# One transformer layer on one core: each half of the second feed-forward product in one step, no bank kept between steps

## The chip, the cores and the metric

One core of a Trainium2 chip runs the kernel. The metric is the device time of one execution in microseconds, the median of several runs.

## The reference

The input x has 4096 tokens of 256 values. The layer is attention with 16 heads of width 16, whose keys and values come from a strided convolution of the normalised input (2048 of them), and then a feed-forward part with hidden size 1024, whose weights are made ternary and rescaled.

```python
x = x + attn(layernorm(x), q_w, q_b, k_w, k_b, v_w, v_b, conv_w, conv_b, out_w, out_b)
h = bitlinear(layernorm(x), w_fc) + gate * (layernorm(x) @ v.T @ fast_b.T @ u.T)
r = relu(h)
x = x + bitlinear(r * r, w_proj)
```

The change concerns `bitlinear(r * r, w_proj)`, the second product: 1024 hidden values down to 256.

## The kernel before

**Blocks and steps.** The tokens are tiled in 8 chunks of 512. For each chunk the 16 heads are taken in 4 groups of 4, which gives 32 blocks (`NB`). A block goes through the 2048 keys in 16 steps (`KT`), so the main loop has 512 steps. Block b, step kt is written (b, kt).

In a step, for each of the four heads, TensorE makes a 128x512 tile of scores (`score_tile`, L466), ACT takes its exponential into a ring of eight tiles in SBUF (`exponentials`, L1038), and TensorE multiplies the tiles of the step before by the values (`times_v`, L485) into one PSUM bank reserved for that. In the first and the last step of a block these products have full width and aren't split in two pieces. Between the scores, TensorE also makes the scores from which the row maxima of the next block are found (`max_scores`, L445), in two double banks named wide, each reduced by DVE (`reduce_max`, L770); a step has two such units. These units end at step 11 of block 30.

**Banks.** PSUM has eight banks. Four are the two wide ones, one belongs to the values' product, and three (`RING_BANKS`) are lent to everything else: score tiles, and the results of all the work that is woven in. In the last block the four wide banks are lent too (`LATE_BANKS`). `BankTable.lend` gives each use the bank whose newest use is oldest. TensorE then waits, in `lend` (L357), until the bank's previous user has been read: `s_exp` for a score tile, `s_emptied` for others. With `keep=True` a bank is withheld from all other uses until `release`.

**The tail of a chunk.** When the four blocks of chunk c are done, the rest of its layer is woven into the next four blocks as segments, one at a time, at the end of the steps 3, 5, 7, 9, 11 and 15 (`STAGE_KT`) of each block, beginning at step 3 of the first. In a step with a segment TensorE does its scores, then the segment, then the last piece of the values' product. The 21 segments are: 0 and 1 transposes of the attention's result, 2 and 3 the output projection, 4 nothing on TensorE, 5 and 6 transposes of the normalised rows, 7 to 14 the first feed-forward product (`widen`, L565, six matmuls each, then squared and split into two parts by POOL), 15 to 18 the second product (`narrow`, L574), 19 and 20 the transposes back (`turn_back`, L586), whose bank DVE adds to the rows (`add_rows`, L855) and which SP stores (L1475).

The second product has two halves of 128 output columns; each adds up 16 matmuls (8 hidden tiles, 2 parts) in one bank. Segments 15 and 16 hold eight of these each for the first half, at steps 9 and 11 of the third of the four blocks; segments 17 and 18 those of the second half, at step 15 of the third and step 3 of the fourth block. From 15 to 16, and from 17 to 18, the bank is kept. ACT scales the result into SBUF (`scale_result`, L1105) in segments 16 and 18.

Every engine walks the same list `segments`, in the order of its own program. In a step, DVE does its reductions first, then what a segment has for it; ACT does the four exponentials first; SP issues the placing of the next block's maxima at step 13, four small DMAs (`place_max`, L1434), before a segment of that or a later step. The next chunk's rows are loaded (`load_x1`, L1470) in its segment 0, when the stores of the chunk before are done. Chunk 7 has its tail after the loop, written out separately.

Of the kernel before, what the change touches and what calls it, by code (L numbers as in the profile page):

```python
# [21 lines left out]
class BankTable:  # L22
# [11 lines left out]
    def lend(self, key, keep=False):  # L34
        bank = min((i for i in self.banks if i not in self.kept),
                   key=lambda i: (self.age(i), self.banks.index(i)))
        k = self.count.get(bank, 0)
        if key[0] != "s":
            self.count[bank] = k + 1
        self.at[key] = (bank, k)  # L40
        self.before[key] = self.newest.get(bank, (None, None))[0]
        self.newest[bank] = (key, len(self.at))
        if keep:
            self.kept.add(bank)
# [10 lines left out]
def build_layer(nc, x, q_wT, q_b, k_wT, k_b, v_wT, v_b, conv_w, conv_b, o_wT, o_b,  # L55
# [7 lines left out]
    FT = F // P  # L63
# [31 lines left out]
    with ExitStack() as ctx:  # L95
# [145 lines left out]
        table = BankTable(RING_BANKS)  # L241
# [8 lines left out]
            table.lend(key)  # L250

        WEIGHT_SEGS = 2 + FT + KC * 7
        TAIL_SEGS = 21
        LATE_LAG = 3
        STAGE_KT = (3, 5, 7, 9, 11, 15)
        QUERY_KT = (1, 4, 7, 10)
# [2 lines left out]
        def weight_uses(i):  # L259
            if i == 0:  # L260
                return [("low",)]
            if 2 <= i < 2 + FT:
                return [("w1", i - 2)]
            if i >= 2 + FT:
                c, j = divmod(i - 2 - FT, 7)
                return {3: [("w2t", c, 0)], 6: [("w2t", c, 1)]}.get(j, [])
            return []

        def tail_uses(c, i):
            if i < 2:  # L270
                return [("ta", c, i)]
            if i < 4:
                return [("o", c, i - 2)]
            if i in (5, 6):
                return [("tx", c, i - 5)]
            if 7 <= i < 7 + FT:
                return [("h", c, i - 7)]
            if i in (15, 17):
                return [("n", c, (i - 15) // 2)]
            return [("back", c, i - 19)] if i >= 19 else []  # L280

        def free_of(c, i):

            return ("n", c, (i - 15) // 2) if c >= 0 and i in (16, 18) else None

# [3 lines left out]
        for b in range(NB):  # L291
            for kt in (WEIGHT_KT if b < NG else STAGE_KT):
                now = []
                if kt == 3 and b >= NG and b % NG == 0:
                    now, pending = pending, [(b // NG - 1, i) for i in range(TAIL_SEGS)]
                segments[b, kt] = now + pending[:1]
# [14 lines left out]
        for b in range(NB):  # L311
            if b == NB - 1:
                table.banks.extend(LATE_BANKS)
            for kt in range(KT):
                for g in range(G):
                    table.lend(("s", (b * KT + kt) * G + g))
                if kt == KT - LEAD + 1 and b + 1 < NB:
                    table.lend(("place", b + 1))
                if (b, kt) in query_at:
                    table.lend(("q", query_at[b, kt]))  # L320
                if kt == 2 and b > 0:
                    table.lend(("div", b - 1))
                for c, i in segments.get((b, kt), ()):
                    for key in (tail_uses(c, i) if c >= 0 else weight_uses(i)):
                        table.lend(key, keep=key[0] == "n")
                    if free_of(c, i):
                        table.release(free_of(c, i))
        for key in [("div", NB - 1)] + [(what, LAST, h) for what in ("ta", "o", "tx") for h in range(2)]:
            table.lend(key)
        for f in range(FT):  # L330
# [24 lines left out]
        def tensor(e):  # L355

            def lend(key):  # L357

                i, k = USE[key]
                old = table.before[key]  # L360
                if old is None:
                    if i in LATE_BANKS:
                        e.wait_ge(s_max, len(UNITS))
                elif old[0] == "s":
                    e.wait_ge(s_exp, old[1] + 1)
                else:
                    e.wait_ge(s_emptied[i], USE[old][1] + 1)
                return i, banks[i]

            def emptied(key):  # L370
                i, k = USE[key]
                e.wait_ge(s_emptied[i], k + 1)
# [159 lines left out]
            def turn_attn(c, h, at_bank):  # L532
                emptied(("div", NG * (c + 1) - 1))
                turn(("ta", c, h), attn, h, at_bank)
# [12 lines left out]
            def turn_x2(c, h):  # L547
                key = ("tx", c, h)
                at_bank = lend(key)
                e.wait_ge(s_rows2, QT * c + HT * (h + 1))  # L550
                turn(key, x2, h, at_bank)
# [17 lines left out]
            def narrow(c, k, units):  # L569

                i = USE["n", c, k][0]
                for f in units:
                    for j in range(HALVES):
                        ins = e.matmul(banks[i], w2[:, f, k * P:(k + 1) * P], hidden[:, j, f, :],  # L574
                                       start=(f == 0 and j == 0), stop=(f == FT - 1 and j == HALVES - 1))
                if units[-1] == FT - 1:
                    ins.then_inc(s_filled[i], 1)

            def turn_back(c, h):
                i, bank = lend(("back", c, h))  # L580
                for k in range(KC):
                    emptied(("n", c, k))
                for j in range(HT):
                    q = HT * h + j
                    for k in range(KC):
                        ins = e.transpose(bank[:, j * C + k * P:j * C + (k + 1) * P], yT[:, k, q * P:(q + 1) * P],  # L586
                                          ident[:, :])
                ins.then_inc(s_filled[i], 1)

            def segment(c, i):  # L590
                if c < 0:
                    weights(i)
                elif i < 2:
                    turn_attn(c, i, lend(("ta", c, i)))
                elif i < 4:
                    project(c, i - 2, lend(("o", c, i - 2)))
                elif i in (5, 6):
                    turn_x2(c, i - 5)
                elif 7 <= i < 7 + FT:
                    widen(c, i - 7)  # L600
                elif i in (15, 17):
                    lend(("n", c, (i - 15) // 2))
                    if i == 15:
                        e.wait_ge(s_hidden, 3 * FT * (c + 1))
                        if c == 0:
                            emptied(("w2t", KC - 1, 1))
                    narrow(c, (i - 15) // 2, range(FT // 2))
                elif i in (16, 18):
                    narrow(c, (i - 15) // 2, range(FT // 2, FT))
                elif i >= 19:  # L610
                    turn_back(c, i - 19)

            early = 0
            turn_half(0, 0)
# [92 lines left out]
        def vector(e):  # L707
# [144 lines left out]
            def add_rows(c, h):  # L852
                i, bank = filled(("back", c, h))
                tiles = x1[:, HT * h:HT * (h + 1), :]
                e.tensor_tensor(tiles, bank.rearrange("p (t c) -> p t c", t=HT), tiles, ALU.add) \  # L855
                    .then_inc(s_emptied[i], 1)

            def segment(c, i):
                if c < 0:
                    weights(i)  # L860
                elif i in (2, 3):
                    project(c, i - 2)
                elif i >= 19:
                    add_rows(c, i - 19)

            def normalise_late(h):
                e.wait_ge(s_norm, 4 * (norm_group(LAST, h) + 1))
# [78 lines left out]
        def scalar(e):  # L946
# [154 lines left out]
            def scale_result(c, k):  # L1101
                i, bank = filled(("n", c, k))
                if c == 0 and k == 0:
                    e.wait_ge(s_scales, 4 * (FT + KC))
                e.activation(yT[:, k, :], bank, ACT.Identity, bias=0.0, scale=wstats[:, k, 0:1]) \  # L1105
                    .then_inc(s_emptied[i], 1)

            def segment(c, i):
                if c < 0:
                    weights(i)  # L1110
                elif i < 2:
                    turn_attn(c, i)
                elif i in (5, 6):
                    turn_x2(c, i - 5)
                elif 7 <= i < 7 + FT:
                    widen(c, i - 7)
                elif i in (16, 18):
                    scale_result(c, (i - 15) // 2)

            normalise_slice(0)  # L1120
            turn_slice(0)
# [260 lines left out]
        def sync(e):  # L1382
# [89 lines left out]
            def store(c, h):  # L1472
                i, k = USE["back", c, h]
                e.wait_ge(s_emptied[i], k + 1)
                e.dma_start(rows(out, c)[:, HT * h:HT * (h + 1), :], x1[:, HT * h:HT * (h + 1), :]).then_inc(s_store, 16)  # L1475

            def segment(c, i):
                if c < 0:
                    weights(i)
                elif i == 0:  # L1480
                    load_x1(c)
                elif i >= 19:
                    store(c, i - 19)

            load_slice(0)
            for dst, src in ((ident[:, :], ident_f), (cw[:, :, :], contraction(conv_w)), (cb[:, :], conv_b),
# [95 lines left out]
```

## Time and profile before

| | |
|---|---|
| median of 3 runs | 1713.96 us (1713.62 to 1719.68 us) |
| the profiled execution | 1714.91 us, span 1713.1 us |
| TensorE matmuls | 1647.3 us busy, 96% of the span |
| DVE | 1360.0 us, 79% |
| ACT | 1265.8 us, 74% |
| POOL | 393.3 us, 23% |
| granted TensorE clock, mean | 0.986 |

A busy time is the union of an engine's instructions; matmuls overlap in the pipe, so TensorE at 96% isn't at its peak rate. The span goes from the first to the last instruction. The steps of the loop are regular, and can be cut out of the trace by the start of each step's first score matmul.

### The profile page before, as it was taken

Reading aid. Unit: us, or ns where it says so; the run is one execution under the profiler, and the core shown is the slowest. Engines: PE = TensorE matmul, PEld = TensorE weight load, DVE = VectorE, ACT = ScalarE, POOL = GpSimd, SP = SyncE. Lnnn points to the kernel's source line nnn. Section 1 sums busy time; section 2 is a strip of 40 time slices with the busy share of each in tenths; the row PEclk is TensorE's granted clock in tenths of the full one; section 3 lists DMA queues with packets and bytes.
Section 4 is the critical chain, followed back from the end, with each engine's and each line's share of the span. In section 5 each row is a group of like instructions: output and inputs, shape, how many; then the busy total and the mean of one; then the engine's idle time right before and its main releaser. Section 6 shows DMA issues by size and latency. Waiting matters only on the chain. (4 is left out here: it accounts for less than half of the span.)

```text
span 1713.1 us, 35991 instructions
## 1 busy us (share of the span) xinstructions
PE 1647.3 (96%) x13330; PEld 696.8 (41%) x13330; DVE 1360.0 (79%) x1387; ACT 1265.8 (74%) x2333; POOL 393.3 (23%) x503
## 2 busy tenths in 40 slices
PE   5999999999999999999999999999999999999986
PEld 3534333344434444344434444344434444344435
DVE  7778787988789877997789887997789877997504
ACT  6457676877777777877777776877777876877781
POOL 7344313023201330023201330023201230023203
PEclk9989899999999999999999999999999999999998
DMA  6521121201001010201001010201001010200000
GB/s 185 104 56 51 50 68 38 45 2 20 2 14 32 2 20 8 39 2 20 2 14 32 2 20 2 45 2 20 2 14 32 2 20 2 45 2 2 2 25 13
DMA packets 32587, 45.29 MB, mean 26 GB/s; under 512 B 4340, under 2 KB 19076, under 8 KB 32404
## 3 DMA queue, kind: packets, MB, share of 16 engines
q1 hardware_dynamic: 32416, 43.00, 11.0%
q8 instruction: 109, 1.79, 0.5%
q14 instruction: 62, 0.51, 0.1%
HBM read 27.68 MB, written 14.68 MB: 25 GB/s over the span
## 5 line engine op out<-in xcount | busy, mean ns | idle before, releaser
L770 DVE TENSOR_REDUCE maxes<-wide 128x2 f32<-128x1024 f32 x1024 | 1236.0, 1224 | 228.3 <-PE wide L445 227.3
L1038 ACT ACTIVATE ring<-bank 128x512 f32<-128x512 f32 x2011 | 1087.8, 596 | 270.2 <-PE bank L466 187.0
L445 PE MATMUL wide<-keys,queries 48*128 48x512 f32 x2048 | 748.0, 452 | 13.4 <-DVE maxes L770 12.9
L466 PE MATMUL bank<-queries,keys 50*128 50x512 f32 x2011 | 748.5, 450 | 12.0 <-ACT ring L1038 9.3
L485 PE MATMUL bank<-ring,values 128*17 128x256 f32 (+1 forms) x7680 | 630.9, 401 | 3.5 <-ACT ring L1038 2.7
L466 PEld LDWEIGHTS bank<-queries,keys 50*128 50x128 f32 x2011 | 309.4, 186 | 473.8 <-ACT ring L1038 319.8
L445 PEld LDWEIGHTS wide<-keys,queries 48*128 48x128 f32 x2048 | 302.8, 186 | 34.0 <-issue 33.3
L485 PEld LDWEIGHTS bank<-ring,values 128*17 128x17 f32 x7680 | 127.3, 95 | 326.4 <-issue 237.1
L1233 POOL TENSOR_SCALAR mparts<-maxs 128x16 fp32r<-128x16 f32 x32 | 7.1, 221 | 499.7 <-DVE maxs L778 480.3
L1311 POOL TENSOR_TENSOR relu<-relu 128x512 f32<-128x512 f32 x56 | 58.3, 1042 | 251.2 <-ACT relu L1093 250.9
L1315 POOL TENSOR_TENSOR hidden<-relu,hidden 128x512 fp32r<-128x512 f32 x56 | 72.1, 1287 | 4.7
L574 PE MATMUL bank<-hidden,w 128*128 128x512 f32 x240 | 64.7, 408 | 0.0
L1093 ACT ACTIVATE relu<-bank 128x512 f32<-128x512 f32 x56 | 33.5, 598 | 41.3 <-PE bank L565 41.3
L1279 POOL TENSOR_TENSOR x<-x,ob_all 128x1024 f32<-128x1024 f32 x8 | 19.0, 2376 | 159.6 <-DMA x<-x 159.6
L574 PEld LDWEIGHTS bank<-hidden,w 128*128 128x128 f32 x240 | 42.9, 188 | 17.0 <-ACT ring L1038 5.0
L565 PE MATMUL bank<-xT_hi,w_hi 128*128 128x512 f32 x116 | 41.9, 442 | 0.0
L1178 POOL TENSOR_SCALAR rstd<-meanvar 128x2 f32<-128x2 f32 (+1 forms) x20 | 4.9, 244 | 153.1 <-DVE meanvar L720 149.5
L1302 POOL TENSOR_SCALAR xT_hi<-attnT 128x512 fp32r<-128x512 f32 x14 | 8.7, 620 | 132.2 <-ACT attnT L1065 132.2
L565 PE MATMUL bank<-xT_hi,w_lo 128*128 128x512 f32 x116 | 36.4, 395 | 0.0
L565 PE MATMUL bank<-xT_lo,w_hi 128*128 128x512 f32 x116 | 36.3, 393 | 0.0
L1313 POOL TENSOR_SCALAR hidden<-relu 128x512 fp32r<-128x512 f32 x56 | 34.8, 621 | 4.9
L423 PE MATMUL bank<-xnT,qw 128*128 128x512 f32 x64 | 33.4, 647 | 0.0
(146 smaller groups left out, 891.7 us busy)
## 6 DMA issues: line engine op xcount, KB each, us to landing
queries<-q_parts SPq DMA_DIRECT2D x96, 128.0 KB, 4.1
q_parts<-xT_lo SPq DMA_DIRECT2D x30, 256.0 KB, 2.0
x<-x SPq DMA_DIRECT2D x8, 512.0 KB, 5.8
out<-x SPq DMA_DIRECT2D x16, 256.0 KB, 2.2
keys<-k_parts SPq DMA_DIRECT2D x24, 128.0 KB, 4.4
ring<-x SPq DMA_DIRECT2D x2, 1024.0 KB, 6.5
x_slice<-x SPq DMA_DIRECT2D x2, 1024.0 KB, 11.2
queries<-mrows SPq DMA_DIRECT2D x128, 4.0 KB
```

The lines of the kernel that those rows point to most:

```text
L423: ins = e.matmul(bank, qw[:, k, hc * P:(hc + 1) * P], xnT[:, k, 1 + c * CH:1 + (c + 1) * CH], start=(k == 0), stop=(k == KC - 1))
L445: ins = e.matmul(bank[:, half * BANK:(half + 1) * BANK], queries[rows, b % SLOTS, gp, q * P:(q + 1) * P], keys[rows, b % NG * GP + gp, at ...
L466: e.matmul(bank, keys[rows, b % NG * GP + g // 2, kt * P:(kt + 1) * P], queries[rows, b % SLOTS, g // 2, :]).then_inc(s_score, 1)
L485: ins = e.matmul(pv_bank[32 * g:32 * g + VW, cols], values[:, kt, b % NG * G + g, :], probs[(G * step + g) % RING][:, cols], start=(kt == ...
L565: ins = e.matmul(bank, w[:, k, at], xT[:, k, :], start=(n == 0 and k == 0), stop=(n == 2 and k == KC - 1))
L574: ins = e.matmul(banks[i], w2[:, f, k * P:(k + 1) * P], hidden[:, j, f, :], start=(f == 0 and j == 0), stop=(f == FT - 1 and j == HALVES - 1))
L770: e.tensor_reduce(maxes[:, b % 2, q, 2 * gp:2 * gp + 2, at], wide[n % 2][:, :].rearrange("p (j n) -> p j n", j=2), AX_X, ALU.max) \
L1038: e.activation(probs[n % RING], banks[USE["s", n][0]], ACT.Exp).then_inc(s_exp, 1)
L1093: e.activation(relu[:, :], bank, ACT.Relu).then_inc(s_emptied[i], 1)
L1311: e.tensor_tensor(buf, buf, buf, ALU.mult).then_inc(s_hidden, 1)
L1313: e.tensor_scalar(hidden[:, 0, f, :], buf, 1.0, 1.0, ALU.mult, ALU.mult).then_inc(s_hidden, 1)
L1315: e.tensor_tensor(hidden[:, 1, f, :], buf, hidden[:, 0, f, :].bitcast(F32), ALU.subtract) \
```

## The change

The second product has two segments instead of four, 15 and 16, each with the sixteen matmuls of one half; `scale_result` follows in the same segment. No bank is kept: the half's bank is lent, filled and emptied in one step. The transposes back are segments 17 and 18 instead of 19 and 20. So, of a chunk's four blocks:

| step | before | after |
|---|---|---|
| third block, 9 | first half, matmuls 1 to 8 | first half, all 16 |
| third block, 11 | first half, 9 to 16 | second half, all 16 |
| third block, 15 | second half, 1 to 8 | transposes back 0, addition, store |
| fourth block, 3 | second half, 9 to 16 | transposes back 1, addition, store |
| fourth block, 5 and 7 | transposes back 0 and 1, additions, stores | nothing |

```diff
--- before.py
+++ after.py
@@ -250,7 +250,7 @@
             table.lend(key)
 
         WEIGHT_SEGS = 2 + FT + KC * 7
-        TAIL_SEGS = 21
+        TAIL_SEGS = 19
         LATE_LAG = 3
         STAGE_KT = (3, 5, 7, 9, 11, 15)
         QUERY_KT = (1, 4, 7, 10)
@@ -275,13 +275,9 @@
                 return [("tx", c, i - 5)]
             if 7 <= i < 7 + FT:
                 return [("h", c, i - 7)]
-            if i in (15, 17):
-                return [("n", c, (i - 15) // 2)]
-            return [("back", c, i - 19)] if i >= 19 else []
-
-        def free_of(c, i):
-
-            return ("n", c, (i - 15) // 2) if c >= 0 and i in (16, 18) else None
+            if i in (15, 16):
+                return [("n", c, i - 15)]
+            return [("back", c, i - 17)] if i >= 17 else []
 
 
 
@@ -322,9 +318,7 @@
                     table.lend(("div", b - 1))
                 for c, i in segments.get((b, kt), ()):
                     for key in (tail_uses(c, i) if c >= 0 else weight_uses(i)):
-                        table.lend(key, keep=key[0] == "n")
-                    if free_of(c, i):
-                        table.release(free_of(c, i))
+                        table.lend(key)
         for key in [("div", NB - 1)] + [(what, LAST, h) for what in ("ta", "o", "tx") for h in range(2)]:
             table.lend(key)
         for f in range(FT):
@@ -598,17 +592,15 @@
                     turn_x2(c, i - 5)
                 elif 7 <= i < 7 + FT:
                     widen(c, i - 7)
-                elif i in (15, 17):
-                    lend(("n", c, (i - 15) // 2))
+                elif i in (15, 16):
+                    lend(("n", c, i - 15))
                     if i == 15:
                         e.wait_ge(s_hidden, 3 * FT * (c + 1))
                         if c == 0:
                             emptied(("w2t", KC - 1, 1))
-                    narrow(c, (i - 15) // 2, range(FT // 2))
-                elif i in (16, 18):
-                    narrow(c, (i - 15) // 2, range(FT // 2, FT))
-                elif i >= 19:
-                    turn_back(c, i - 19)
+                    narrow(c, i - 15, range(FT))
+                elif i >= 17:
+                    turn_back(c, i - 17)
 
             early = 0
             turn_half(0, 0)
@@ -860,8 +852,8 @@
                     weights(i)
                 elif i in (2, 3):
                     project(c, i - 2)
-                elif i >= 19:
-                    add_rows(c, i - 19)
+                elif i >= 17:
+                    add_rows(c, i - 17)
 
             def normalise_late(h):
                 e.wait_ge(s_norm, 4 * (norm_group(LAST, h) + 1))
@@ -1114,8 +1106,8 @@
                     turn_x2(c, i - 5)
                 elif 7 <= i < 7 + FT:
                     widen(c, i - 7)
-                elif i in (16, 18):
-                    scale_result(c, (i - 15) // 2)
+                elif i in (15, 16):
+                    scale_result(c, i - 15)
 
             normalise_slice(0)
             turn_slice(0)
@@ -1479,8 +1471,8 @@
                     weights(i)
                 elif i == 0:
                     load_x1(c)
-                elif i >= 19:
-                    store(c, i - 19)
+                elif i >= 17:
+                    store(c, i - 17)
 
             load_slice(0)
             for dst, src in ((ident[:, :], ident_f), (cw[:, :, :], contraction(conv_w)), (cb[:, :], conv_b),
```

## Rows read from the trace of the kernel before

**Rows 1.** The page's costliest groups: busy, mean ns of one, idle before.
```profile
L770 DVE TENSOR_REDUCE maxes<-wide 128x2 f32<-128x1024 f32 x1024 | 1236.0, 1224 | 228.3 <-PE wide L445 227.3
L1038 ACT ACTIVATE ring<-bank 128x512 f32<-128x512 f32 x2011 | 1087.8, 596 | 270.2 <-PE bank L466 187.0
```

**Rows 2.** Steps 8 to 12 and 15, block 14: window, length, PE, PEld, DVE, ACT, POOL busy.
```profile
828.68:831.12 2.44, 2.44 (x28) 0.86 (x25) 1.64 (x2) 1.93 (x5) 2.04 (x3) 1.00 0.00 0
831.12:835.63 4.51, 4.51 (x36) 2.29 (x33) 3.25 (x3) 2.57 (x5) 0.91 (x1) 1.00 0.00 0
835.63:838.28 2.66, 2.66 (x28) 0.96 (x25) 1.64 (x2) 1.98 (x4) 0.00 (x0) 1.00 0.00 0
838.28:843.01 4.72, 4.72 (x36) 2.45 (x33) 3.48 (x4) 2.81 (x6) 0.46 (x2) 1.00 0.01 3
843.01:845.45 2.44, 2.44 (x28) 0.86 (x25) 1.63 (x2) 2.01 (x5) 0.00 (x0) 1.00 0.00 0
850.89:855.36 4.47, 4.47 (x36) 2.29 (x33) 3.24 (x3) 2.58 (x5) 0.00 (x0) 1.00 0.01 2
```

**Rows 3.** Timeline of TensorE in block 5: matmuls of a first-product segment.
```profile
402.89 0.63 PE L565 MATMUL bank<-xT_hi,w_lo 128*128 128x512 f32 x2
403.36 0.62 PE L565 MATMUL bank<-xT_lo,w_hi 128*128 128x512 f32 x2
```

**Rows 4.** Timeline, block 14: start, length; scores of steps 8 and 10.
```profile
829.90 0.49 PE L466 MATMUL bank<-queries,keys 50*128 50x512 f32 x1
...
830.24 0.40 PE L466 MATMUL bank<-queries,keys 50*128 50x512 f32 x1
...
836.86 0.50 PE L466 MATMUL bank<-queries,keys 50*128 50x512 f32 x1
...
837.30 0.50 PE L466 MATMUL bank<-queries,keys 50*128 50x512 f32 x1
```

**Rows 5.** Busy time in steps 0, 1, 2, 3 and 5 of block 15.
```profile
855.36:858.45 3.08, 2.64 (x20) 0.87 (x17) 2.08 (x2) 2.17 (x4) 0.00 (x0) 1.00 0.00 0
858.45:861.62 3.18, 2.64 (x20) 0.87 (x17) 2.45 (x3) 2.66 (x5) 0.00 (x0) 1.00 0.00 0
861.62:865.16 3.54, 3.31 (x32) 1.38 (x29) 2.91 (x4) 2.17 (x4) 0.00 (x0) 1.00 0.02 5
865.16:870.03 4.87, 4.77 (x36) 2.44 (x33) 2.95 (x4) 2.72 (x5) 0.00 (x0) 1.00 0.01 2
872.52:875.55 3.03, 3.03 (x32) 1.28 (x29) 3.03 (x3) 2.56 (x5) 0.00 (x0) 1.00 0.00 0
```

**Rows 6.** Busy time in steps 0, 1 and 2 of block 13.
```profile
754.13:756.74 2.60, 2.39 (x20) 0.86 (x17) 2.01 (x3) 2.35 (x5) 1.90 (x2) 1.00 0.00 0
756.74:759.43 2.69, 2.59 (x20) 0.99 (x17) 2.46 (x3) 2.55 (x5) 0.00 (x0) 1.00 0.00 0
759.43:762.46 3.04, 3.04 (x32) 1.28 (x29) 2.69 (x3) 2.18 (x5) 0.00 (x0) 1.00 0.00 0
```

**Rows 7.** Waits of TensorE, 855.3 to 870 us: total us, times, longest.
```profile
PE bank L466 <- ACT ring L1038: 1.0, 2, 0.5
```

**Rows 8.** Instructions of L855: ns min/median/max, first and last start.
```profile
L855 DVE TENSOR_TENSOR x<-bank,x x14: 681/681/692, 488.8 to 1709.3; 128x512 f32<-128x512 f32 x14
```

**Rows 9.** Timeline of DVE around the end of block 14.
```profile
849.26 4.87 DVE L770 TENSOR_REDUCE maxes<-wide 128x2 f32<-128x1024 f32 x4 [0.57 <-PE wide L445]
```

**Rows 10.** Busy time, block 30 step 15, block 31 steps 3, 5, 6, 9.
```profile
1623.89:1628.18 4.29, 4.29 (x32) 2.20 (x29) 0.00 (x0) 2.57 (x5) 0.00 (x0) 1.00 0.03 7
1635.41:1639.44 4.03, 4.03 (x32) 2.06 (x29) 0.27 (x1) 2.57 (x6) 0.00 (x0) 1.00 0.00 0
1641.41:1644.24 2.83, 2.64 (x28) 1.06 (x25) 0.45 (x1) 2.66 (x6) 0.00 (x0) 1.00 0.00 0
1644.24:1646.21 1.98, 1.98 (x24) 0.64 (x21) 0.24 (x1) 1.48 (x4) 0.00 (x0) 1.00 0.40 131
1651.01:1653.23 2.22, 2.04 (x24) 0.64 (x21) 0.00 (x0) 2.08 (x5) 0.00 (x0) 1.00 0.07 24
```

## Prediction

> **What bounds the kernel now.** I read the page's busy shares first, then the costliest groups, then the busy time of each engine step by step (cut at the first score matmul of each step), and last the waits and the timeline of the steps around the second product. TensorE has the largest share of the span in the table above, and DVE and ACT are not far behind: per step DVE makes two reductions of 1224 ns (2.45 us) and ACT four exponentials of 596 ns, but both groups show idle time ahead of them, ended by TensorE [rows 1]. A step with no segment takes 2.44 us, and TensorE is busy for all of it; a segment comes on top of that [rows 2]. So in the loop time is TensorE's: what a step costs is 2.44 us plus its segment, plus what TensorE loses to a missing bank.
>
> I call step kt of the chunk's third block (2, kt), of its fourth (3, kt). Chunk 2's tail lies in blocks 12 to 15: the third is 14, the fourth 15. Its product shows two things.
>
> First, half a product is a segment of eight matmuls and costs 4.51 - 2.44 = 2.07 us [rows 2]. Matmuls of the same 128x512 shape start 0.235 us apart (0.47 us for two) inside a group [rows 3]; eight make 1.88 us, so 0.19 us per segment is entry and exit.
>
> Secondly, the steps in which a bank is kept are long though they hold the same work. (2, 10) takes 2.66 us against 2.44 us [rows 2]; in it the last two scores start 0.44 us apart (836.86, 837.30) where they otherwise start 0.34 us apart (829.90, 830.24), since with two banks left the next score needs the exponential of the one before last [rows 4]. (2, 11) takes 4.72 us where (2, 9) takes 4.51 us for the same matmuls [rows 2]. (3, 0), (3, 1), (3, 2) take 3.08, 3.18 and 3.54 us [rows 5] against 2.60, 2.69 and 3.04 us in block 13, where no bank is kept [rows 6]. (3, 3) takes 4.87 us against the 4.51 us of (2, 9) [rows 2, 5]. In (3, 0) TensorE is even idle (2.64 us busy of 3.08 us), and the waits of this stretch name what for: L466 on ACT, twice, 1.0 us in all [rows 5, 7].
>
> **The change part by part.** *Merged segments.* A step with all sixteen matmuls of one half costs 2.44 + 0.19 + 16 x 0.235 = 6.39 us. (2, 9) goes from 4.51 to 6.39 us: +1.88. (2, 11), where the second output half now lies, goes from 4.72 to 6.39 us: +1.67 (the kept bank's price is gone from it). (2, 10) falls to 2.44 us: -0.22.
>
> *What this burst does to the others.* ACT and DVE run dry during it; `scale_result` is now behind the exponentials of the burst's own step and ACT holds its next exponentials until the sixteenth matmul is done, but the scores those need stand behind the same burst in TensorE's program. The nearest row is the step after the eight matmuls of (2, 11), where `scale_result` is in the same place: (2, 12) takes 2.44 us [rows 2]. I take 0. No row has 3.95 us of matmuls in one segment, so the other end is a wait after each burst as long as the largest that a missing bank gives here, 0.5 us [rows 7]: 14 x 0.5 = 7.0 us.
>
> *Moved segments.* The product of the second half leaves (2, 15) and (3, 3); `turn_back` comes there from (3, 5) and (3, 7). Such a segment of transposes costs 3.03 - 2.44 = 0.59 us [rows 2, 5]. (2, 15): 4.47 to 3.03 us, -1.44. (3, 3): 4.87 to 3.03 us, -1.84. (3, 5) and (3, 7) fall from 3.03 to 2.44 us: -1.18 together.
>
> *The kept bank.* (3, 1): 3.18 to 2.69 us, -0.49. (3, 2): 3.54 to 3.04 us, -0.50. (3, 0): 3.08 to 2.60 us, -0.48, but here something new can be late. DVE empties the bank of `turn_back` (L855, 681 ns [rows 8]), behind its two reductions. The x4 row of reductions ends at 849.26 + 4.87 = 854.13 us [rows 9]; the segment of (2, 15) begins by 855.36 - 2.07 = 853.29 us, so 0.59 us of transposes are done before that. The addition then runs from 854.13 to 854.81 us. With transposes in place of matmuls (3, 0) begins at 855.36 - 1.44 = 853.92 us, and its third score, some 0.6 us later, needs that bank: up to 0.3 us late. In this step the fourth score waits for ACT anyway (2.39 us busy of 2.60 us in block 13 [rows 6]), which covers most of it. I take +0.1 us; 0 and 0.4 are the ends. In (3, 3) the values' matmuls stand between second and third score again, and the additions of (3, 5) cost nothing there today.
>
> *DMAs and other queues.* The first store of a chunk moves to (2, 15), behind the four DMAs that place the maxima at (2, 13) and far ahead of the next four at (3, 13); the second to (3, 3). Nothing waits for them before the next chunk's `load_x1`. The POOL waits for the product's bank and for `turn_back`'s are met sooner. The maxima's reduction at (2, 11) comes ahead of anything the burst delays, as DVE does it after reductions whose matmuls precede the segment. I cost all of this at 0; the cover is that a whole block lies between.
>
> The sum per chunk: 1.88 - 0.22 + 1.67 - 1.44 - 0.38 - 0.49 - 0.50 - 1.84 - 1.18 = -2.50 us. Of this the two segment borders saved are 2 x 0.19 = 0.38 us, and the rest is the bank. Chunks 0 to 5 repeat the pattern: 6 x 2.50 = 15.0 us.
>
> A rule bears on the border term. The row says 0.19 us per segment. The Trainium skill (TensorEngine Tiling (Array Packing), Key Properties) says that a change of tiling mode drains TensorE, and scores (50 rows) and this product (128 rows) are different modes. The trace agrees in that the border is there; if the 0.19 us were only the wait for a bank instead, the term of 0.38 us per chunk would be nothing, and the gain 2.3 us smaller for six chunks.
>
> *The last chunk tailed in the loop (6)* lies in blocks 28 to 31. (30, 9) to (30, 11) change as above: +3.33 us. After that no maxima are left to make, block 31 has four more banks, and ACT sets much of the pace. (30, 15) goes from 4.29 to 2.83 us, (31, 3) from 4.03 to 2.83 us (a step with `turn_back` there takes 2.83 us), (31, 5) and (31, 7) from 2.83 to 2.22 us, while the two steps behind them, now 1.98 us because ACT got ahead, go to 2.22 us [rows 10]: -1.46 - 1.20 - 1.22 + 0.48 = -3.40 us. (31, 0) to (31, 2), today short since the ring was full after the burst, should give back something: I take 0.2 us. Together +0.13 us, call it 0.1 us slower.
>
> Total: 15.0 - 0.1 = 14.9 us. The profiled execution took 1714.91 us (its span 1713.1 us), so 1700.0 us; it lay 0.95 us above the median of the runs, 1713.96 us, so I forecast 1699.0 us, 0.87% faster. About 0.5% (8.6 us) is what a measurement of this kernel can tell from no change.
>
> **The rivals.** (a) *The forecast's mechanism with a larger burst cost*: each burst of sixteen is followed by a wait of up to 0.5 us. For it speaks that no such segment exists today; against it (2, 12). Time 1699 to 1706 us.
>
> (b) *The long steps are not the bank's doing.* If (3, 0) to (3, 3) are slow because a burst stands just ahead of them in (2, 15), the excess moves with the burst to the steps after (2, 9) and (2, 11). Then only borders are saved: 7 x 0.38 = 2.7 us, 1711 us: the change in banks does not do what it says. Against it: (2, 12) follows a burst and has no excess, and the excess of (3, 3) is inside the step. If half the excess were so, 1705 us.
>
> (c) *DVE and ACT are the real bound, and cannot catch up*: slower. Per step DVE has 2.45 us of reductions against TensorE's 2.44 us, so time in which it runs dry is never won back if it is the bound. The place is the first step after each burst. The price: the reductions of that step late by one (1.22 us) and ACT's exponentials behind `scale_result` (an activation of their size, 0.6 us), 1.8 us per burst, 14 x 1.8 = 25 us, against 14.9 us gained: 1699 + 25 = 1724 us. It decides from 14.9 / 14 = 1.06 us per burst; below that the kernel is no slower. The Trainium skill (Perfetto Trace Analysis, Optimization Strategy) says that where the busiest engine changes over time, interleaving the regimes can help; sixteen matmuls in a row interleave less than eight. Against it: DVE is idle in 228 us ahead of its reductions [rows 1], and after today's bursts the pace is TensorE's at once.
>
> (d) *The bank of `turn_back` is late in full at (3, 0)*: 0.4 in place of 0.1 us, 6 x 0.3 = 1.8 us: 1701 us.
>
> **How the numbers follow.** The forecast with (d) in it (1695 to 1702 us) gets 0.73, (a) 0.15, (b) 0.08 (half of it near 1705, half near 1711), (c) 0.04. The low end adds what is uncertain in chunk 6 (1 us), no stall at (3, 0) (0.6 us) and rounding of nine terms of 0.01 to 0.05 us over six chunks (about 2.5 us): 1695 us. The upper end takes in (a) and half of (b): 1706 us. Faster by over 0.5% means below 1705.4 us: 0.91. Same: 0.06, the most of (b) and the near end of (c). Slower: 0.03.
>
> **What would show it.** In the profile after: two steps per chunk of about 6.4 us and the step after each at 2.44 us; 16 matmuls of L574 in a row spanning about 3.9 us; (3, 0), (3, 1), (3, 2) at 2.6 to 2.7, 2.69, 3.04 us; (2, 15) and (3, 3) at 3.03 us; no wait of L466 for ACT of 0.5 us in the loop but for the block borders. A step after a burst over 2.44 us shows (a) or (c): with TensorE waiting for DVE's reductions it is (c). Excess around 3.5 us in (3, 2) still there shows (b). A (3, 0) near 2.9 us, waiting for L855, shows (d).

## The result, and the profile after

The changed kernel takes 1701.72 us (median of 4 runs, 1701.4 to 1702.57) beside 1716.82 us for the kernel before (4 runs, 1713.62 to 1724.24). The ratio is 0.9903, with a 95% interval of 0.9878 to 0.9929: 1% faster, with some 4 us to either side. The forecast was 1699.0 us, a ratio of 0.991 to the median of the kernel before as it stood then (1713.96 us; with a fourth run it is 1716.82 us), with 1695 to 1706 us as its range.

The costliest groups of the changed kernel's page, for [rows 1] (busy, mean ns of one, idle before it and its releaser):

```profile
L762 DVE TENSOR_REDUCE maxes<-wide 128x2 f32<-128x1024 f32 x1024 | 1234.4, 1224 | 216.9 <-PE wide L439 215.5
L1030 ACT ACTIVATE ring<-bank 128x512 f32<-128x512 f32 x2010 | 1084.9, 596 | 236.1 <-PE bank L460 149.8
```

The reductions and exponentials take what they took, 1224 and 596 ns; ACT's idle time ahead of its exponentials fell from 270 to 236 us. No engine works faster.

The gain is found by cutting the trace. Four stretches of the kernel before: up to block 4, blocks 4 to 27 (the tails of chunks 0 to 5), blocks 28 to 30, and the rest; columns as in [rows 2] (window, length, PE, PEld, DVE, ACT, POOL busy with counts, then the granted clock, DMA share and GB/s):

```profile
0.00:320.78 320.78, 286.82 (x1914) 124.46 (x1915) 250.47 (x329) 206.20 (x373) 122.16 (x144) 0.95 0.29 76
320.78:1481.50 1160.72, 1148.67 (x9748) 475.50 (x9745) 973.66 (x913) 902.46 (x1669) 219.38 (x294) 1.00 0.08 15
1481.50:1628.18 146.68, 145.98 (x1220) 61.74 (x1217) 112.44 (x108) 114.03 (x212) 36.10 (x47) 1.00 0.06 11
1628.18:1713.10 84.92, 65.87 (x460) 35.13 (x456) 23.43 (x39) 43.12 (x81) 15.64 (x18) 0.92 0.06 19
```

and the same four of the changed kernel:

```profile
0.00:325.44 325.44, 291.21 (x1914) 125.89 (x1915) 250.34 (x329) 206.18 (x373) 122.16 (x144) 0.94 0.28 75
325.44:1469.45 1144.00, 1138.31 (x9748) 473.58 (x9745) 971.53 (x913) 900.11 (x1669) 218.61 (x294) 1.00 0.08 16
1469.45:1618.06 148.61, 147.92 (x1232) 63.46 (x1229) 112.95 (x109) 114.67 (x213) 35.97 (x47) 1.00 0.05 11
1618.06:1700.70 82.64, 63.27 (x448) 33.20 (x444) 22.98 (x39) 42.40 (x80) 15.61 (x18) 0.92 0.06 20
```

The six chunks lost 1160.72 - 1144.00 = 16.7 us. What comes from block 28 on (148.61 + 82.64 us against 146.68 + 84.92 us) gained 0.35 us. And the stretch before block 4, which the change does not touch, took 4.7 us longer, with a mean granted clock of 0.94 against 0.95. 16.7 + 0.35 - 4.7 = 12.4 us is the difference of the two spans, 1713.1 and 1700.7 us.

Steps 9, 10, 11, 12 and 15 of block 14 after, for [rows 2]:

```profile
830.34:836.71 6.38, 6.38 (x44) 3.79 (x41) 3.25 (x3) 3.01 (x6) 0.90 (x1) 1.00 0.00 0
836.71:839.15 2.44, 2.44 (x28) 0.86 (x25) 1.63 (x2) 2.00 (x5) 0.00 (x0) 1.00 0.00 0
839.15:845.50 6.35, 6.35 (x44) 3.79 (x41) 3.46 (x4) 3.02 (x6) 0.45 (x2) 1.00 0.01 3
845.50:847.93 2.43, 2.43 (x28) 0.87 (x25) 1.63 (x2) 2.01 (x5) 0.00 (x0) 1.00 0.00 0
853.37:856.38 3.01, 3.01 (x32) 1.28 (x29) 3.01 (x3) 2.57 (x5) 0.00 (x0) 1.00 0.01 3
```

Steps 0, 1, 2, 3 and 5 of block 15 after, for [rows 5]:

```profile
856.38:858.98 2.60, 2.44 (x20) 0.87 (x17) 2.60 (x4) 2.06 (x4) 0.00 (x0) 1.00 0.31 101
858.98:861.67 2.69, 2.60 (x20) 0.98 (x17) 2.46 (x3) 2.56 (x6) 0.00 (x0) 1.00 0.03 6
861.67:864.68 3.01, 3.01 (x32) 1.28 (x29) 2.68 (x3) 2.17 (x5) 0.00 (x0) 1.00 0.00 0
864.68:867.70 3.01, 3.01 (x32) 1.28 (x29) 2.98 (x5) 2.17 (x4) 0.00 (x0) 1.00 0.01 3
870.12:872.55 2.43, 2.43 (x28) 0.87 (x25) 2.43 (x3) 2.17 (x5) 0.00 (x0) 1.00 0.08 24
```

The two steps with sixteen matmuls take 6.38 and 6.35 us, and the steps behind them 2.44 and 2.43 us. (3, 0) to (3, 2) are at the 2.60, 2.69 and 3.01 us of a block without a kept bank [rows 6]; in the kernel before, TensorE's score matmuls waited twice for ACT in this stretch [rows 7], and now no wait of a matmul is recorded there. (3, 3) takes 3.01 us and (3, 5) 2.43 us.

### The profile page after: what moved, and what is told of

It is laid out like the page before. It is cut to its first block and busy times, and to the rows that moved or that the text cites. A ratio compares the mean times of both kernels' runs of the same rounds, so it can differ in the third digit from the quotient of the medians.

```text
span 1700.7 us, 35991 instructions
## 1 busy us (share of the span) xinstructions
PE 1640.7 (96%) x13330; PEld 696.1 (41%) x13330; DVE 1357.8 (80%) x1387; ACT 1263.4 (74%) x2333; POOL 392.3 (23%) x503
## 5 line engine op out<-in xcount | busy, mean ns | idle before, releaser
L762 DVE TENSOR_REDUCE maxes<-wide 128x2 f32<-128x1024 f32 x1024 | 1234.4, 1224 | 216.9 <-PE wide L439 215.5
L460 PE MATMUL bank<-queries,keys 50*128 50x512 f32 x2010 | 740.1, 448 | 6.8 <-ACT ring L1030 3.2
L568 PE MATMUL bank<-hidden,w 128*128 128x512 f32 x240 | 61.2, 402 | 0.7 <-POOL hidden L1307 0.7
L1097 ACT ACTIVATE x<-bank,wstats 128x512 f32<-128x512 f32 x15 | 10.3, 687 | 46.8 <-PE bank L568 46.8
```

Source lines behind the costliest of these rows:

```text
L460: e.matmul(bank, keys[rows, b % NG * GP + g // 2, kt * P:(kt + 1) * P], queries[rows, b % SLOTS, g // 2, :]).then_inc(s_score, 1)
L762: e.tensor_reduce(maxes[:, b % 2, q, 2 * gp:2 * gp + 2, at], wide[n % 2][:, :].rearrange("p (j n) -> p j n", j=2), AX_X, ALU.max) \
```

## The experiments

Each ran beside the kernel before. Small effects are read from step lengths in chunk 2 and from the length of blocks 4 to 27, which reads 1144.00, 1143.83 and 1142.62 us in three profiles of the changed kernel (the two further ones are told last). Single steps are steadier: of blocks 14 and 15, the steps of these three profiles agree within 0.03 us. Whole times differ by several microseconds for one and the same kernel, and the largest part of that lies up to block 4, as is shown there.

### A bank withheld and not used

```diff
                 for c, i in segments.get((b, kt), ()):
+                    if c >= 0 and i in (16, 18):
+                        table.release(("n", c, 0) if i == 16 else ("back", c, 0))
                     for key in (tail_uses(c, i) if c >= 0 else weight_uses(i)):
-                        table.lend(key)
+                        table.lend(key, keep=c >= 0 and i in (15, 17))
```

Expected: 

> The changed kernel, but a lent bank is withheld idle in the steps in which the kernel before kept one: the first half's from (2, 9) to (2, 11), that of the first transposes back from (2, 15) to (3, 3). Bank theory: (2, 10) goes from 2.44 to 2.66 us, (2, 11) up by 0.2 to 0.3, (3, 0), (3, 1), (3, 2) to 3.08, 3.18 and 3.54 us, (3, 3) up by 0.35, 2.2 to 2.4 us per chunk, 13 to 15 us slower than the changed kernel in all (six chunks; the seventh has spare banks), close to the kernel before. Burst theory (the long steps came from a burst of matmuls just ahead of them): no step changes, within 1 us of the changed kernel.

Measured: 1726.84 us (1724.31 to 1727.48), ratio to the kernel before 1.0056, interval 1.0034 to 1.0078. Blocks 4 to 27 take 1162.51 us, 18.5 us more than in the changed kernel. Steps 10 and 11 of block 14, then 0 to 3 of block 15:

```profile
844.35:847.00 2.65, 2.65 (x28) 0.96 (x25) 1.64 (x2) 2.21 (x5) 0.00 (x0) 1.00 0.00 0
847.00:853.91 6.91, 6.65 (x44) 3.96 (x41) 3.48 (x4) 2.81 (x6) 0.46 (x2) 1.00 0.01 2
864.85:867.94 3.08, 2.64 (x20) 0.87 (x17) 2.88 (x4) 2.18 (x4) 0.00 (x0) 1.00 0.27 90
867.94:871.12 3.18, 2.64 (x20) 0.87 (x17) 2.46 (x3) 2.66 (x5) 0.00 (x0) 1.00 0.00 0
871.12:874.66 3.54, 3.31 (x32) 1.38 (x29) 2.92 (x4) 2.17 (x4) 0.00 (x0) 1.00 0.00 0
874.66:878.57 3.91, 3.37 (x32) 1.43 (x29) 3.25 (x5) 2.28 (x4) 0.00 (x0) 1.00 0.01 2
```

The waits of TensorE in those four steps of block 15 (total us, times, longest):

```profile
PE bank L462 <- ACT ring L1032: 1.0, 2, 0.5
PE bank L582 <- ACT ring L1032: 0.4, 1, 0.4
```

(2, 10), (3, 0), (3, 1) and (3, 2) take 2.65, 3.08, 3.18 and 3.54 us: within 0.01 us the lengths of the kernel before [rows 2, 5], with the same two waits of L462 (the score matmul here) for ACT, though no burst of matmuls stands ahead of (3, 0). The withheld bank by itself makes these steps long. (2, 11) and (3, 3) became longer than was expected, 0.56 and 0.90 us over the changed kernel, and so the whole is 18.5 us where 13 to 15 us was expected. By the program, the bank is given back there just before the segment borrows, so it counts as the newest and the segment gets another, still unread: the row of L582 (transposes back) waiting 0.4 us for ACT is that, and L570 (the product) waits 0.3 us in (2, 11). This part is the experiment's own and not in the kernel before, which gives the bank back after the segment. The kernel before has an excess of 0.21 and 0.36 us in these two steps [rows 2, 5]; what the experiment has above that, 0.89 us per chunk, makes 5.3 us, and without it 13.2 us are left.

### The second half and the transposes where they were

```diff
-            if i in (15, 16):
-                return [("n", c, i - 15)]
-            return [("back", c, i - 17)] if i >= 17 else []
+            if i in (15, 17):
+                return [("n", c, (i - 15) // 2)]
+            return [("back", c, i - 19)] if i >= 19 else []
```

and the same numbers in each engine's `segment`, with `TAIL_SEGS = 21`; 16 and 18 are empty.

Expected: 

> The changed kernel, but the second half of the product (all sixteen matmuls) in (2, 15) and the transposes back in (3, 5) and (3, 7), where the kernel before had them. No bank is kept. Bank theory: (2, 15) takes 6.4 us, (3, 0), (3, 1), (3, 2) stay at 2.60, 2.69 and 3.04 us, the whole within 1 us of the changed kernel. Burst theory: (3, 0) to (3, 2) go back towards 3.08, 3.18, 3.54 us, about 1.5 us per chunk, 9 us slower in all.

Measured: 1701.55 us (1700.36 to 1702.27), ratio 0.9907, interval 0.9888 to 0.9926; blocks 4 to 27 1144.15 us. Step 15 of block 14 and steps 0 to 2 of block 15:

```profile
849.02:855.37 6.35, 6.35 (x44) 3.79 (x41) 3.24 (x3) 3.03 (x6) 0.00 (x0) 1.00 0.01 1
855.37:857.97 2.60, 2.37 (x20) 0.82 (x17) 1.80 (x2) 2.31 (x5) 0.00 (x0) 1.00 0.03 6
857.97:860.66 2.69, 2.59 (x20) 0.99 (x17) 2.44 (x3) 2.55 (x5) 0.00 (x0) 1.00 0.00 0
860.66:863.69 3.03, 3.03 (x32) 1.28 (x29) 2.70 (x3) 2.17 (x5) 0.00 (x0) 1.00 0.00 0
```

A burst of sixteen matmuls now stands right ahead of (3, 0), and (3, 0) to (3, 2) take 2.60, 2.69 and 3.03 us. The burst does not make them long. Moving the segments is worth nothing by itself.

### Both halves in one step

```diff
-                return [("n", c, i - 15)]
+                return [("n", c, k) for k in range(KC)] if i == 15 else []
...
-                elif i in (15, 16):
-                    lend(("n", c, i - 15))
-                    if i == 15:
-                        e.wait_ge(s_hidden, 3 * FT * (c + 1))
-                        if c == 0:
-                            emptied(("w2t", KC - 1, 1))
-                    narrow(c, i - 15, range(FT))
+                elif i == 15:
+                    for k in range(KC):
+                        lend(("n", c, k))
+                        if k == 0:
+                            e.wait_ge(s_hidden, 3 * FT * (c + 1))
+                            if c == 0:
+                                emptied(("w2t", KC - 1, 1))
+                        narrow(c, k, range(FT))
```

Expected: 

> The changed kernel with both halves of the product in (2, 9), 32 matmuls in one segment in two banks, nothing in (2, 11). If a burst costs the others nothing and a segment has 0.19 us of entry and exit: (2, 9) takes 2.44 + 0.19 + 32 x 0.235 = 10.15 us, (2, 10) and (2, 11) 2.44 us, 0.15 to 0.2 us less per chunk, 1.0 to 1.4 us faster than the changed kernel. If long bursts cost a wait afterwards (rival a), (2, 10) is over 2.44 us, by 0.5 us or more, and it is 2 us or more slower.

Measured: 1698.47 us (1693.38 to 1699.8), ratio 0.9884, interval 0.986 to 0.9908; blocks 4 to 27 1141.68 us. Steps 9, 10 and 11 of block 14:

```profile
823.17:833.28 10.11, 10.11 (x60) 6.79 (x57) 3.25 (x3) 3.70 (x7) 0.91 (x1) 1.00 0.00 0
833.28:835.72 2.44, 2.44 (x28) 0.86 (x25) 1.63 (x2) 2.01 (x5) 0.00 (x0) 1.00 0.00 0
835.72:838.15 2.43, 2.43 (x28) 0.86 (x25) 2.43 (x3) 2.17 (x5) 0.00 (x0) 1.00 0.04 7
```

32 matmuls take 10.11 - 2.44 = 7.67 us in one piece, and the next step takes 2.44 us. The three steps together are 14.98 us against 6.38 + 2.44 + 6.35 = 15.17 us: 0.19 us less per chunk, 1.1 us in six; blocks 4 to 27 are 0.9 to 2.3 us shorter than in the changed kernel's profiles. So a burst of twice the changed kernel's length leaves no wait behind it.

### The values' product between the eights

```diff
-                    narrow(c, i - 15, range(FT))
+                    narrow(c, i - 15, range(FT // 2))
+                    times_v(now_step[0] - 1, PIECES - 1)
+                    narrow(c, i - 15, range(FT // 2, FT))
```

and that piece is left out behind the segment.

Expected: 

> The changed kernel, each half still in one step and no bank kept, but the last piece of the values' product, which stands behind the segment, put between the eighth and the ninth matmul. This isolates the price of a segment's borders: one more group of matmuls is entered and left. If that is 0.19 us (the forecast's term), (2, 9) and (2, 11) go from 6.38 and 6.35 us to some 6.55 us each, 0.4 us per chunk, 2.7 us slower in all. If the 0.19 us of the kernel before were a wait for a bank, nothing changes.

Measured: 1707.64 us (5 runs, 1703.16 to 1709.95), ratio 0.9924, interval 0.9891 to 0.9958; blocks 4 to 27 1145.90 us. Steps 9 and 11 of block 14:

```profile
834.26:840.85 6.58, 6.58 (x44) 3.71 (x41) 3.25 (x3) 2.57 (x5) 0.91 (x1) 1.00 0.00 0
843.28:849.82 6.54, 6.54 (x44) 3.71 (x41) 3.46 (x4) 2.58 (x5) 0.46 (x2) 1.00 0.01 3
```

6.58 and 6.54 us: 0.20 and 0.19 us more than without the split, with the same matmuls, TensorE busy throughout, and no bank involved. This is the price of one more entry and exit of the product. The split also changes what follows the product, a score in place of the values' product; that the merging of two segments above gives the same 0.19 us says that this matters little. Blocks 4 to 27 are 1.9 to 3.3 us longer than in the changed kernel's profiles, where six times 0.39 us makes 2.3. The rest of the 6 us between this median and the changed kernel's is not in these steps: the stretch up to block 4 alone takes 329.10 us in this profile, 3.7 us more than in the changed kernel's first.

### Both transposes back in one step as well

On top of both halves in one step:

```diff
-            return [("back", c, i - 17)] if i >= 17 else []
+            return [("back", c, h) for h in range(2)] if i == 17 else []
...
-                elif i >= 17:
-                    turn_back(c, i - 17)
+                elif i == 17:
+                    for h in range(2):
+                        turn_back(c, h)
```

Expected: 

> Both halves in (2, 9) as in the run with 32 matmuls, and both transposes back, additions and stores in (2, 15), nothing in (3, 3). Border term alone: (2, 15) takes 2.44 + 0.59 + 0.43 = 3.46 us, (3, 3) 2.44 us, 0.15 us per chunk less than with 32 matmuls alone. Late-bank theory (rival d in the prediction): DVE's two additions end some 1.4 us after its reductions, the third score of (3, 0) needs the second bank, and (3, 0) goes from 2.60 to 2.9 or 3.1 us: 0.2 to 0.3 us per chunk slower on balance, 1 to 2 us in all.

Measured: 1701.62 us (1701.1 to 1704.58), ratio 0.9896, interval 0.9868 to 0.9925; blocks 4 to 27 1142.03 us. Step 15 of block 14, steps 0 and 3 of block 15:

```profile
852.17:855.72 3.54, 3.54 (x36) 1.70 (x33) 3.54 (x4) 2.58 (x5) 0.00 (x0) 1.00 0.01 2
855.72:858.37 2.65, 2.55 (x20) 0.93 (x17) 2.64 (x4) 2.06 (x4) 0.00 (x0) 1.00 0.55 184
864.07:866.50 2.43, 2.43 (x28) 0.86 (x25) 2.39 (x5) 1.77 (x4) 0.00 (x0) 1.00 0.01 3
```

3.54 + 2.65 + 2.43 = 8.62 us against the 3.01 + 2.60 + 3.01 = 8.62 us of the changed kernel: level. The second group of transposes costs 3.54 - 3.01 = 0.53 us in (2, 15), where a step of its own had 3.01 - 2.43 = 0.58 us: it saved only 0.05 us, not 0.15, and (3, 0) lost 0.05, not 0.3 us. Both guesses were too large, and neither is worth anything on balance.

### The transposes ahead of the projection and of the first product in pairs

```diff
-                return [("ta", c, i)]
+                return [("ta", c, h) for h in range(2)] if i == 0 else []
...
-                return [("tx", c, i - 5)]
+                return [("tx", c, h) for h in range(2)] if i == 6 else []
```

on top of the last one, and accordingly on TensorE, ACT and POOL.

Expected: 

> The run before this one, and also both transposes of the attention's result in segment 0 and both of the normalised rows in segment 6, their banks read by ACT, each in place of two segments. Border term alone: 0.15 us less per pair, 0.3 us per chunk, 2 us faster than the run before. If ACT's two copies (0.6 us each) ahead of its exponentials make the next step's scores late, those steps are longer by up to 0.6 us and it is level or slower.

Measured: 1700.84 us (1698.19 to 1703.5), ratio 0.9888, interval 0.9857 to 0.9919; blocks 4 to 27 1140.90 us, 1.1 us less than the run before, where 2 us was expected. Steps 3 and 5 of block 12:

```profile
717.33:720.88 3.55, 3.55 (x36) 1.70 (x33) 3.23 (x5) 2.88 (x6) 2.38 (x1) 1.00 0.00 0
723.33:725.75 2.43, 2.43 (x28) 0.86 (x25) 2.43 (x3) 2.17 (x5) 0.00 (x0) 1.00 0.00 0
```

This pair takes 3.55 us where it took 3.04 + 3.03 in two steps, one of which is now 2.43: 0.1 us less, and the other pair is alike. A border between groups of transposes is cheaper than the 0.15 us of the expectation. ACT's two copies delay nothing that shows.

### The changed kernel twice more

Expected with the first three: 

> The changed kernel once more, on the same chip as the next three, so that they have something to stand beside. Bank theory and burst theory alike: some 15 us under the kernel before; steps (2, 9) and (2, 11) 6.38 and 6.35 us, (3, 0) to (3, 3) 2.60, 2.69, 3.03, 3.03 us. If the 4 us that blocks 0 to 3 took longer in its first profile are a matter of where the half-clock stretches fall, they will fall elsewhere here.

Expected with the last three: 

> The changed kernel once more beside the other three of this call: steps of blocks 4 to 31 within 0.5 us of its first profile in sum, and whatever differs in the whole lies in blocks 0 to 3, where the half-clock stretches are.

Measured: 1704.15 us (1700.29 to 1709.41), ratio 0.9925, interval 0.9895 to 0.9954; and 1700.34 us (1695.43 to 1700.91), ratio 0.9879, interval 0.9849 to 0.9909. Blocks 4 to 27 missed the 0.5 us of the second expectation: 1143.83 us is near the first profile's 1144.00, but 1142.62 us is 1.4 us short, spread over many steps by some 0.01 us each, and that is more than half of the 2.3 us by which the whole span differs. The cause stays open. The first stretch, up to block 4, takes 332.43 and 324.16 us, where the first profile has 325.44 us.

Most of what that stretch varies by goes with the granted clock. The first profile of the changed kernel has, among others, this stretch at half clock:

```profile
209.40:216.20 6.80, 6.80 (x35) 2.63 (x39) 3.66 (x4) 2.96 (x6) 6.37 (x6) 0.50 0.01 3
```

and its second this one:

```profile
209.50:233.30 23.80, 23.52 (x103) 8.21 (x103) 13.34 (x12) 11.35 (x21) 13.00 (x10) 0.50 0.01 1
```

It begins at the same time in the same program, not elsewhere as was expected, and lasts 6.8 us with 35 matmuls in the one and 23.8 us with 103 in the other. In both it begins as a wait of TensorE for DVE ends. The waits of TensorE from 195 to 236 us, first profile:

```profile
PE wide L439 <- DVE maxes L762: 2.7, 1, 2.7
```

second profile:

```profile
PE wide L439 <- DVE maxes L762: 3.1, 1, 3.1
```

The wait is 2.7 or 3.1 us, and behind it the clock is granted at the lower of its two levels, 1.2 instead of 2.4 GHz. From 292 to 1650 us the granted clock is 1.00 in each profile. Up to block 4, the clock is at the lower level for 34.1 us in the kernel before, for 41.0, 58.0 and 41.0 us in the three profiles of the changed kernel. In the first of these, the difference to the kernel before is as much as one further stretch, shown here in the changed kernel and then at the same place in the kernel before:

```profile
120.60:127.40 6.80, 6.80 (x38) 2.56 (x38) 3.06 (x7) 2.54 (x5) 6.10 (x8) 0.50 0.06 19
```

```profile
120.60:127.40 6.80, 6.58 (x53) 2.66 (x46) 6.18 (x6) 4.50 (x9) 6.13 (x8) 1.00 0.08 22
```

The third profile of the changed kernel doesn't have it. So half clock comes and goes between runs of one kernel. Of the 4.7 us that the first stretch lost beside the kernel before, 6.9 us more at half clock explain 3.4 us at most; another 0.9 us lies ahead of the first score matmul (95.37 against 94.49 us), and the rest stays open.

## Why the prediction came out, and what was off

**What bounds the kernel: right.** The step lengths gave the gain term by term, and from block 4 to block 30 DVE and ACT kept up in all the changed steps but (3, 0), which is told below.

**The merged segments: right.** Forecast 6.39 us per step, measured 6.38 and 6.35 us; the border of 0.19 us per segment is measured alone by the split (0.20 and 0.19 us) and by 32 matmuls in one piece (0.19 us). The Trainium skill (TensorEngine Tiling (Array Packing), Key Properties) says that TensorE drains when the tiling mode changes. The runs agree in this much: one more change into the product and out of it costs 0.2 us where no bank and no wait is in play. That the drain is the mechanism was not tested apart.

**The burst: right at 0.** Neither 3.9 nor 7.7 us of matmuls in one piece left a wait. Rival (a) falls, and rival (c) with it, which needed 1.06 us per burst: DVE and ACT run dry in the burst and follow at once behind it. The Trainium skill (Perfetto Trace Analysis, Optimization Strategy) says that interleaving can help where the busiest engine changes over time. Here the steps beside a burst are TensorE's as much as the burst, and less interleaving cost nothing.

**The kept bank: right.** (3, 1) and (3, 2) gave 0.49 and 0.53 us against 0.49 and 0.50 us. The steps that the moved transposes now stand in, (2, 15) and (3, 3), take 3.01 us where 3.03 us was forecast. Rival (b) falls by two runs: the withheld bank without a burst brings the long steps back, and the burst ahead of (3, 0) without a kept bank does not.

**The late bank at (3, 0): right that it is late, 0.1 us too dear.** DVE around the end of block 14 in the changed kernel (start, length, instruction):

```profile
852.95 3.65 DVE L762 TENSOR_REDUCE maxes<-wide 128x2 f32<-128x1024 f32 x3
856.52 0.68 DVE L847 TENSOR_TENSOR x<-bank,x 128x512 f32<-128x512 f32 x1
```

The score matmuls in (3, 0), and the wait of a weight load in it (total us, times, longest):

```profile
856.38 0.49 PE L460 MATMUL bank<-queries,keys 50*128 50x512 f32 x1
...
856.72 0.39 PE L460 MATMUL bank<-queries,keys 50*128 50x512 f32 x1
857.26 0.49 PE L460 MATMUL bank<-queries,keys 50*128 50x512 f32 x1
...
857.67 0.40 PE L460 MATMUL bank<-queries,keys 50*128 50x512 f32 x1
```

```profile
PEld bank L460 <- DVE x L847: 0.6, 1, 0.6
```

The reductions delay the addition (L847) until 856.52 us and it ends at 857.20 us; the weights of the third score, whose bank it empties, wait for it, and the third score starts at 857.26 us, 0.54 us behind the second, where in step 0 of block 13 it is 0.23 us in either kernel. The fourth, which in block 13 waits for ACT until 1.19 us behind the first, starts at 1.29 us, and the step takes 2.60 us as in [rows 6]. Of 0.31 us that the third is late, 0.10 reach the fourth and nothing reaches the next step. Rival (d), 0.4 us, did not happen, and even two banks emptied by DVE cost only 0.05 us.

**The seventh chunk: 0.1 us slower forecast, 0.35 us faster measured, with all that comes behind it.** Step 15 of block 30, steps 3 and 5 of block 31, for [rows 10]:

```profile
1615.24:1618.06 2.82, 2.82 (x28) 1.19 (x25) 0.45 (x1) 2.57 (x5) 0.00 (x0) 1.00 0.02 4
1625.29:1627.85 2.56, 2.56 (x28) 1.06 (x25) 0.72 (x2) 2.08 (x5) 0.00 (x0) 1.00 0.00 0
1629.82:1632.04 2.22, 2.04 (x24) 0.64 (x21) 0.00 (x0) 2.08 (x5) 0.00 (x0) 1.00 0.24 17
```

Two of its steps came out as forecast or near (2.82 and 2.22 us). (31, 3) takes 2.56 us where 2.83 us was expected, and TensorE is busy for all of it, where the step that the forecast was read from has it idle for 0.19 us [rows 10]; why it is not idle here was not tested. (31, 0) to (31, 2), where 0.2 us was to be given back, gave back nothing. These two terms, 0.27 and 0.2 us, are the difference between forecast and measurement.

**The sum.** Per chunk 2.50 us was forecast and 16.7 / 6 = 2.79 us measured. Of the missing 0.29 us, 0.11 is the late bank's, 0.05 is (2, 11), 0.05 is (3, 4), the step after the kept bank's return, which was long too and which the sum left out, and 0.05 is in (2, 15) and (3, 2); the rest is hundredths. In all 17.1 us were gained where 14.9 us was forecast.

**The term that is missing from the sum** is the first stretch: 4.7 us more than in the profile of the kernel before, up to 3.4 us of it by the lower clock. It worked against the underestimate of 2.2 us, so the profiled execution came at 1702.57 us where 1700.0 us was forecast. That the total came so near is in part luck: two errors of opposite sign, one of which the forecast could not know. The terms of the sum are borne out by the steps, not by the total. A range from a sum against one profile ought to have held this term: the stretch reads 320.78 us before and 319.34 to 332.43 us in all the profiles taken since, though none of the changes is to work done in it.

## What to carry to other kernels

Where one engine is busy throughout and the rest have slack, cut its trace into steps and compare steps with the same work: a bank kept across steps showed here as steps that are 0.2 to 0.5 us too long, in part as wider spacing between matmuls for which no wait is recorded. Borrow and return such a bank within one step, even if that step gets a long burst: with the slack that the other engines have here, 7.7 us in one piece cost nothing. Merging segments also saved an entry and exit of 0.19 us each for full-height products, and 0.05 to 0.1 us for transposes.

## What the runs showed of the hardware beyond that

With the bank kept, (2, 10) takes 0.22 us longer while TensorE counts as busy for all of it: the loss is in the spacing of overlapping matmuls [rows 4]. A list of waits alone from (3, 0) to (3, 3) would have found 1.0 us [rows 7], of the 2.4 us that the bank costs in a chunk (2.79 us less two borders of 0.19 us).

The fastest of the versions by blocks 4 to 27 pairs every segment that was tried (1140.90 us), and by whole time the one with both halves in one step (1698.47 us). Their lead of 1 to 3 us over the changed kernel is smaller than what the stretch up to block 4 moves from profile to profile, so only the step lengths show it.
